# Looser order of the bucket sums, and bucket positions kept as two bf16 parts, in the scatter stage of a two-layer graph network

## The diff under test

The running positions are kept as two bf16 tiles, `high_part` and `low_part`, counted from the middle of a part so that the two hold them. ScalarE now writes the new high part from PSUM (`head`), VectorE the rest (`move_on`). The count product in PSUM starts from both parts, and the rank product reads both through the bf16 identity instead of `k.base` through the f32 one. The offset of the part is added where the place is made. VectorE adds the sums of `h - 2` instead of `h - 1`, TensorE makes the sums of `h - 1` instead of `h` behind the ranks of a group, the tile numbers are loaded once for four groups, and the rings of `wide` and `high` go from two to four.

```diff
-        wide = c.sb("m_wide", [P, 2, W * P], BF16)
+        wide = c.sb("m_wide", [P, RING, W * P], BF16)
-        high = c.sb("m_high", [STACK, 2, W * P], BF16)
+        high = c.sb("m_high", [STACK, RING, W * P], BF16)
...
             def bring(i, r):
-                g, s = RING * i + r, r % 2
-                wait(sp, members, g - 1)
-                wait(sp, picks, g - 1)
+                g = RING * i + r
+                wait(sp, members, g - RING + 1)
+                wait(sp, picks, g - RING + 1)
...
-                dve.tensor_tensor(place[:, r], spot[:], k.skip[:, items(g)], ALU.add).then_inc(places, 1)
+                dve.scalar_tensor_tensor(place[:, r], spot[:], float(n * PAIRS * ALIGN + HALF), k.skip[:, items(g)],
+                                         ALU.add, ALU.add).then_inc(places, 1)
             def move_on(g, s, n):
-                dve.wait_ge(counted, g + 1)
+                dve.wait_ge(headed, g + 1)
                 wait(dve, ranked, g)
-                dve.tensor_tensor(k.base[:, 1 - s], k.base[:, s], ps_count[:, 0:TILES], ALU.add).then_inc(based, 1)
+                dve.tensor_tensor(low_part[:, 1 - s], ps_count[:, 0:TILES], high_part[:, 1 - s], ALU.subtract).then_inc(based, 1)
...
-            def add(h, s):
-                tiles = load_numbers(nc, mybir.EngineType.DVE, tile_of[:, pairs(h)], TILES - 1)
+            def homes(h, n):
+                return load_numbers(nc, mybir.EngineType.DVE, tile_of[:, bass.ds(h * PG, n * PG)], TILES - 1)
+            def add(h, s, tiles):
...
+                if sums:
+                    skip = 2 if isinstance(top, int) and top == 0 else 0
+                    tiles = homes(top - 2 + skip, RING - skip)
...
-                    if sums and not (isinstance(h, int) and h == 0):
-                        add(h - 1, (r - 1) % 2)
+                        if r >= skip:
+                            add(top + r - 2, r % 2, tiles[PG * (r - skip):])
...
             def count(g, s, n):
-                pe.wait_ge(based, g + n + 1)
+                pe.wait_ge(based, g + 2 * n + 2)
+                pe.matmul(ps_count[:, 0:TILES], k.identb[:], high_part[:, s], start=True, stop=False)
+                pe.matmul(ps_count[:, 0:TILES], k.identb[:], low_part[:, s], start=False, stop=False)
                 for t in range(W):
-                    mm = pe.matmul(ps_count[:, 0:TILES], k.allb[:], hot[:, s, t, 0:TILES], start=(t == 0), stop=(t == W - 1))
+                    mm = pe.matmul(ps_count[:, 0:TILES], k.allb[:], hot[:, s, t, 0:TILES], start=False, stop=(t == W - 1))
             def before(g, s):
-                pe.matmul(rank, k.ident[:], bc(k.base[:, s].unsqueeze(1), [P, W, TILES]), start=True, stop=False)
+                pe.matmul(rank, k.identb[:], bc(high_part[:, s].unsqueeze(1), [P, W, TILES]), start=True, stop=False)
+                pe.matmul(rank, k.identb[:], bc(low_part[:, s].unsqueeze(1), [P, W, TILES]), start=False, stop=False)
...
-                    if sums:
-                        sum_up(i - LAG, r)
+                    h = RING * (i - LAG) + r
+                    if sums and not (isinstance(h, int) and h == 0):
+                        sum_up(h - 1, (r - 1) % RING)
...
+            def head(g, s):
+                act.wait_ge(counted, g + 1)
+                wait(act, ranked, g)
+                act.copy(high_part[:, 1 - s], ps_count[:, 0:TILES]).then_inc(headed, 1)
             def step(i, sums):
                 for r in range(RING):
+                    head(RING * i + r, r % 2)
                     send(i, r)
```

More of the change, by code:

```diff
@@ L44 @@
 FILLS = 7
+HALF = PAIRS * ALIGN // 2
+assert HALF < 2 ** 16
 PB = -(-PAIRS // P)
@@ L587, in _ @@
             link_up(dve.tensor_tensor(need[:], upto[:], need[:], ALU.subtract))
+            link_up(dve.tensor_scalar(k.begin[:], need[:], float(ALIGN), float(HALF), ALU.mult, ALU.subtract))
             for n in range(PARTS):
-                link_up(dve.tensor_scalar(k.begin[:, n], need[:, n], float(ALIGN), float(n * PAIRS * ALIGN), ALU.mult, ALU.add))
-            link_up(dve.tensor_tensor(k.fill_at[:].rearrange("a (r t) -> a r t", r=PARTS), k.begin[0:1], total[0:1, :, 0:TILES], ALU.add))
+                link_up(dve.scalar_tensor_tensor(k.fill_at[:, n * TILES:(n + 1) * TILES], k.begin[0:1, n], float(n * PAIRS * ALIGN + HALF),
+                                                 total[0:1, n, 0:TILES], ALU.add, ALU.add))
             for n in range(PARTS):
@@ L868, in stage_messages0 @@
         chunks = back[:].rearrange("p r q (j d) -> p r (q j) d", j=2)
-        wide_in = [c.sem("m_wide_in0"), c.sem("m_wide_in1")]
+        wide_in = [c.sem(f"m_wide_in{r}") for r in range(RING)]
         members, hots, picks, ranked, read, spots, places, types, masked, summed, rowed, counted = (
@@ L872, in stage_messages0 @@
                                       "summed", "rowed", "counted"))
-        based = c.sem("m_based")
+        high_part = c.sb("m_high_part", [P, 2, TILES], BF16)
+        low_part = c.sb("m_low_part", [P, 2, TILES], BF16)
+        based, headed = c.sem("m_based"), c.sem("m_headed")
         landed = [c.sem(f"m_landed{r}") for r in range(RING)]
@@ L902, in bring @@
             def bring(i, r):
-                g, s = RING * i + r, r % 2
-                wait(sp, members, g - 1)
-                wait(sp, picks, g - 1)
-                sp.dma_start(wide[:, s], group(dsts, g).partition_broadcast(P)).then_inc(wide_in[s], 16)
-                sp.dma_start(high[:, s], group(highs, g).partition_broadcast(STACK)).then_inc(wide_in[s], 16)
+                g = RING * i + r
+                wait(sp, members, g - RING + 1)
+                wait(sp, picks, g - RING + 1)
+                sp.dma_start(wide[:, r], group(dsts, g).partition_broadcast(P)).then_inc(wide_in[r], 16)
+                sp.dma_start(high[:, r], group(highs, g).partition_broadcast(STACK)).then_inc(wide_in[r], 16)
             def fetch(i, r):
@@ L962, in _, with matrices @@
         def _(dve):
-            def matrices(g, s, i):
+            def matrices(g, r, i):
+                s = r % 2
                 wait(dve, summed, g - 1)
-                dve.wait_ge(wide_in[s], 32 * (i + 1))
-                dve.tensor_scalar(member[:, s].rearrange("p w e -> p (w e)"), wide[:, s], k.iota_p[:, 0:1], None,
+                dve.wait_ge(wide_in[r], 32 * (i + 1))
+                dve.tensor_scalar(member[:, s].rearrange("p w e -> p (w e)"), wide[:, r], k.iota_p[:, 0:1], None,
                                   ALU.is_equal).then_inc(members, 1)
@@ L972, in matrices, with results @@
                 wait(dve, ranked, g - 1)
-                dve.tensor_scalar(pick[:, s], high[:, s], k.type_row[:, 0:1], None, ALU.is_equal).then_inc(picks, 1)
-            def results(g, r, i):
+                dve.tensor_scalar(pick[:, s], high[:, r], k.type_row[:, 0:1], None, ALU.is_equal).then_inc(picks, 1)
+            def results(g, r, i, n):
                 s = r % 2
@@ L985, in results @@
                 wait(dve, landed[r], 16 * W * i)
-                dve.tensor_tensor(place[:, r], spot[:], k.skip[:, items(g)], ALU.add).then_inc(places, 1)
+                dve.scalar_tensor_tensor(place[:, r], spot[:], float(n * PAIRS * ALIGN + HALF), k.skip[:, items(g)],
+                                         ALU.add, ALU.add).then_inc(places, 1)
             def move_on(g, s, n):
-                dve.wait_ge(counted, g + 1)
+                dve.wait_ge(headed, g + 1)
                 wait(dve, ranked, g)
-                dve.tensor_tensor(k.base[:, 1 - s], k.base[:, s], ps_count[:, 0:TILES], ALU.add).then_inc(based, 1)
+                dve.tensor_tensor(low_part[:, 1 - s], ps_count[:, 0:TILES], high_part[:, 1 - s], ALU.subtract).then_inc(based, 1)
             def begin(n):
-                wait(dve, based, RING * PER * n + n)
-                dve.tensor_copy(k.base[:, 0], k.begin[:, n]).then_inc(based, 1)
+                wait(dve, based, RING * PER * n + 2 * n)
+                wait(dve, headed, RING * PER * n)
+                wait(dve, ranked, RING * PER * n - 1)
+                dve.tensor_copy(high_part[:, 0], k.begin[:, n]).then_inc(based, 1)
+                dve.wait_ge(based, RING * PER * n + 2 * n + 1)
+                dve.tensor_tensor(low_part[:, 0], k.begin[:, n], high_part[:, 0], ALU.subtract).then_inc(based, 1)
             def choose(i, r):
@@ L1012, in step @@
             def step(i, n, sums):
+                top = RING * (i - LAG)
+                if sums:
+                    skip = 2 if isinstance(top, int) and top == 0 else 0
+                    tiles = homes(top - 2 + skip, RING - skip)
                 for r in range(RING):
                     g = RING * i + r
-                    matrices(g, r % 2, RING // 2 * i + r // 2)
-                    h = RING * (i - LAG) + r
+                    matrices(g, r, i)
                     if sums:
                         choose(i - LAG, r)
-                    if sums and not (isinstance(h, int) and h == 0):
```

(23 more changed lines are left out.)

## What the kernel has to compute

```python
h = jnp.maximum(_layernorm(x), 0.0)
# layer 0: what a node takes from its neighbours
x_col = h[dst]
neigh = x_col * jax.nn.sigmoid(x_col @ Wa_w + Wa_b)
aggr = jax.ops.segment_sum(neigh, src, num_segments=12500)
x = x + jnp.tanh(h @ Wn_w + Wn_b + (aggr @ Wg_w + Wg_b))
# layer 1: softmax attention over the edges into each dst
h = jnp.maximum(_layernorm(x), 0.0)
x = x + attention(h, emb_rel[edge_type_460], src, dst) + h @ loop_weight
```

## Baseline

| What | Value |
|---|---|
| Median of 3 runs (lowest to highest) | 5409.19 us (5407.59 to 5412.15) |
| The profiled execution: its own time, its span | 5430.26 us, 5428.5 us |
| Mean granted TensorE clock | 0.73 |
| Busy share: TensorE, VectorE, ScalarE, GpSimd | 69%, 64%, 49%, 62% |
| Indirect DMAs of the scatter, first to last start | 348.0 to 2641.2 us, 1664 of them |

### Its profile

One profiled execution on the slowest core, in us unless ns is written; L12 is line 12 of the kernel. 1 busy time (PEld: TensorE's weight loads), 2 busy tenths in 40 slices (PEclk: granted clock), 3 DMA queues, 4 the chain that ended last, 5 costly groups with the idle time before them and its releaser, 6 DMA issues. The chain is left out here.

```text
span 5428.5 us, 118933 instructions
## 1 busy us (share of the span) xinstructions
PE 3745.2 (69%) x23756; PEld 2779.1 (51%) x23757; DVE 3453.1 (64%) x10166; ACT 2635.8 (49%) x6674; POOL 3379.9 (62%) x3384
## 2 busy tenths in 40 slices
PE   1366676777777777777665457777777777777774
PEld 1254454666665666666555434444444444444442
DVE  3665556778777777777655665555555555555555
ACT  0111111334333333443564257677777777777774
POOL 2037777677777777777300077777777777777771
PEclk8587878999999999999998755555555555555555
DMA  3565534786687767776555533333333333333334
GB/s 108 124 144 131 116 89 124 182 190 163 161 191 186 170 160 159 160 159 157 148 155 137 128 82 76 76 80 74 74 79 74 74 78 74 77 74 74 79 73 108
DMA packets 585091, 646.65 MB, mean 119 GB/s; under 512 B 109233, under 2 KB 518642, under 8 KB 584632
## 3 DMA queue, kind: packets, MB, share of 16 engines
q1 hardware_dynamic: 413279, 396.10, 31.3%
q0 software_dynamic: 107328, 215.37, 15.5%
q10 hardware_dynamic: 64153, 32.28, 2.4%
HBM read 459.60 MB, written 196.53 MB: 121 GB/s over the span
## 5 line engine op out<-in xcount | busy, mean ns | idle before, releaser
L1154 POOL DMA_INDIRECT message_rows<-m_rows,m_place x1664 | 1727.3, 1038 | 597.9 <-issue 509.7
L1561 POOL DMA_INDIRECT g_rows<-h_rows,g_place x1664 | 1610.8, 968 | 586.6 <-issue 424.1
L1730 PE MATMUL g_ps<-g_rows,g_member 128*128 128x129 f32 x3328 | 1204.8, 494 | 446.4 <-DVE acc L1662 240.9
L1730 PEld LDWEIGHTS g_ps<-g_rows,g_member 128*128 128x128 f32 x3328 | 830.8, 311 | 744.5 <-issue 360.1
L1085 PE MATMUL m_ps_sum<-m_back,m_match 128*128 128x128 f32 x4992 | 685.8, 288 | 463.9 <-ACT m_match L1126 458.4
L1115 ACT COPY m_rows<-m_ps_rows 128x512 f32<-128x512 f32 x416 | 243.6, 585 | 1539.4 <-PE m_ps_rows L1068 956.9
L1085 PEld LDWEIGHTS m_ps_sum<-m_back,m_match 128*128 128x128 f32 x4992 | 607.8, 196 | 528.4 <-issue 377.6
L1800 ACT ACTIVATE g_member<-g_away,g_weight,g_minus 128x128 f32<-128x128 f32 x1664 | 820.1, 493 | 61.0 <-PE g_ps L1730 0.4
L1662 DVE SCALAR_TENSOR_TENSOR acc<-acc,g_shrink,g_ps 128x129 f32 x1664 | 577.6, 347 | 395.9 <-DVE acc L1662 208.8
L1795 ACT ACTIVATE g_away<-iota,dst_cols 128x128 f32<-128x128 f32 x1664 | 644.9, 388 | 0.0
L1010 DVE TENSOR_TENSOR sum_rows<-sum_rows,m_ps_sum 128x128 f32 x1248 | 358.7, 287 | 352.8 <-PE m_ps_sum L1085 206.0
(11 more groups left out here) (275 smaller groups left out, 4796.7 us busy)
## 6 DMA issues: line engine op xcount, KB each, us to landing
m_back<-message_rows SPq DMA_DIRECT2D x1248, 129.0 KB
m_wide<-item_dst SPq DMA_DIRECT2D x416, 128.0 KB
g_wide<-item_dst SPq DMA_DIRECT2D x104, 512.0 KB
message_rows<-zero SPq DMA_DIRECT2D x392, 129.0 KB, 4.8
m_high<-item_high SPq DMA_DIRECT2D x416, 87.0 KB
message_rows<-m_rows,m_place POOLq DMA_INDIRECT x1664
g_rows<-h_rows,g_place POOLq DMA_INDIRECT x1664
pre_rows<-sum_rows ACTq DMA_DIRECT2D x14, 448.0 KB, 6.5
```

The lines of the kernel that those rows point to most:

```text
L1154: pool.indirect_dma_start(k.table_d[:], bass.IndirectOffsetOnAxis(place[:, r, t:t + 1], 0), rows[:, r, t, :], None, bounds_check=SPOTS - 1 ...
L1561: pool.indirect_dma_start(rows[:, r, j, 1:D + 2], None, k.h1_d[:], bass.IndirectOffsetOnAxis(place[:, r, j:j + 1], 0)).then_inc(row_in[r], 16)
L1730: pe.matmul(ps[:, j % BANKS, 0:D + 1], member[:, j % SLOTS], rows[:, r, j, 0:D + 1], start=True, stop=True).then_inc(summed, 1)
```

## Timing with the edit

Run time went up by 2.0%.

The kernel became slower. The change took 5518.82 us (median of 4 runs, 5512.45 to 5522.28) against 5408.99 us before (median of 4 runs); the ratio is 1.0201, with a 95% interval from 1.0183 to 1.0219, or 110 us more. The profiled execution took 5522.28 us with a span of 5520.5 us, 92 us more than the span of before; the profiled execution of before lay 21 us above its own median.

A forecast was written before the change was run, and what follows sets the result against it. The prediction took GpSimd to bound the scatter: 45 us gained there and 5 us in the sums after it, less some 8 us for register loads, made 42 us less, about 5367 us, with a range from 5315 to 5410 us.

The forecast's parts named there:

- new register loads, no longer hidden in a wait, take back some 8 us: Register loads that the change exposes, formerly hidden in a wait: a loss of some 8 us.
- GpSimd is what bounds this stage: Scatter, 348 to 2641 us: GpSimd bounds it, four indirect DMAs per group, 5.51 us for each of 416 groups.
- The bound of 88 us for what can come back: Scatter: only GpSimd's waits for VectorE's places (78.9 us) and ScalarE's rows (9.0 us) can return, at most 88 us.
- the 509.7 us called gaps between two indirect DMAs: GpSimd in the scatter: 509.7 us as its own gaps of 0.3 us between two indirect DMAs, waiting for nobody.
- Taking waits off VectorE: VectorE: the wait for the sums (206.0 us) and most of the wait for wide rows (67.9 us) should go.
- strongest way to the other side: VectorE's next positions wait for ScalarE's copy; 0.1 us more per group gives about 5450 us; slower by over 0.2%: 0.10.
- the 50 us (45 in the scatter and 5 behind it): Gains: 45 us, half of GpSimd's waits in the scatter, and 5 us in the 108 groups of sums after it.

The follow-up runs named there:

- the looser order and the deeper rings alone: Kernel before, with sums of h - 2 added, TensorE's sums one group later and rings of four; three-number loads in adds, f32 positions, bf16 src_tile: 5321.93 us, ratio 0.9875.

## Looking back

### Why the prediction was wrong

The prediction said 5367 us, a gain of 42 us, with 0.78 on faster. The kernel lost 110 us.

**The main cause.** The twelve tile numbers of a step are loaded in one instruction of VectorE's sequencer, ahead of the first matrix of the step, and it stops VectorE for 3.5 us where no other instruction of VectorE runs meanwhile. With three numbers loaded in each add again, and all else of the change kept, the kernel took 5322.3 us, 0.9874 of the time before; the change took 1.0201 of it. The difference, 0.0327 of 5409 us or about 177 us, is what the load at the start of a step costs. The rest of the change brought 68 us; the two together make the 110 us lost. The kernel before with nothing but this load took 5591.2 us, 1.0369 of its time. With the load of twelve moved behind the first match of the step it was 5344.8 us, 0.9922. Where the load stands decides most of it. Whether it is gathered decides the rest, and more so at the bad place: with three numbers loaded ahead of each group's matrices the kernel took 5417.9 us, 1.0052. So the place costs 1.8% with threes and 2.8% with twelve, and the gathering 0.5% at the good place and 1.5% at the bad one.

**The step that failed** is the term "new register loads, no longer hidden in a wait, take back some 8 us": it was 177 us. The prediction saw that loads would come out into the open, and put a price on them from nothing in the rows: it took a load for cheap and left open which queued work would hide it. The price was there to be read. A load of three numbers on VectorE took a median of 756 ns in the trace before, and one ran from 1998.8 to 1999.57 us beneath the matrices of its group, before the add at 2000.61. Four times that in one stretch is some 3 us, once per step, in 77 steps of the scatter and 27 behind it: over 300 us if bare, as an estimate. In the trace of the change the loads took 297 us, and 295 us of it were bare; before it was 41 of 329 us.

**Why 177 us and not 300.** The steps (four groups each) show the room. With the loads in the adds, a group on VectorE was often 4.6 us long, while GpSimd needs 16 issues of about 1.03 us with gaps of 0.3 us for a step, 21.3 us. That leaves VectorE some 3 us of room in four groups. A step of the change had 3.5 us of hole and then 1.7 us of wait for TensorE's sums, which ran at 1.2 GHz after TensorE had stood for 3.9 us. In the third part of the scatter, 104 groups, the step took 22.5 us before, 23.9 us with the change and 21.6 us with the loads in the adds. So 2.3 us of 5.2 came through; the rest vanished in the room. Over the whole scatter that is 175 us, 2400.8 us from first to last indirect DMA against 2225.5 us with the loads in the adds. Behind the scatter, to the last add, the sums took 305 us instead of 275 us, 30 us more. The two traces thus differ by some 200 us; they come from chips on which the kernel before differed by 19 us, which is why the cost is taken from the ratios. How much of it the clock costs by itself was not separated from the hole: no run had one without the other. That three numbers ahead of each group, bare for as long in sum, cost 96 us and not 177 fits a cost of TensorE's long stand, but does not prove it. Moving the load behind the match lowered both, the hole to 2.1 us and the wait for sums to 0.9 us on average, and a step of the third part was then 21.6 us again.

**What was right.** GpSimd is what bounds this stage as long as VectorE keeps up: with the loads in the adds, no wait of GpSimd within the scatter was longer than its usual 0.3 us. The bound of 88 us for what can come back held too. One reading beside it was off: of the 509.7 us called gaps between two indirect DMAs, 31.0 us stand ahead of the first. Taking waits off VectorE brings time back. And the copy by ScalarE in the chain of positions costs no time that was measured. The prediction's strongest way to the other side, 5450 us, named that copy. VectorE waited 38 us for it in the whole trace of the change, and the two parts put alone into the kernel before made it faster, 5349.0 us against 5390.0 us. So the direction of this rival was right by luck: the loss came from the loads.

**What was too small.** The rest of the change is worth 68 us and not the 50 us (45 in the scatter and 5 behind it) that stood in the sum ahead of the loads. In the traces all of it lies in the scatter: 2293.2 us before, 2225.5 us with the loads in the adds. Behind the scatter nothing came back, 274.6 us against 273.2 us. The 68 us come with the looser order and the deeper rings alone, 5321.9 us; with the two parts on top it was 5322.3 us. The two parts alone gained 41 us. The gains overlap: either takes time out of the same chain, and GpSimd's own pace ends both. In the profile with the loads in the adds, GpSimd's waits for places and rows within the scatter were 33 us in place of 88, none longer than 0.3 us.

**What stays open.** In the profiles, the time from the last add to the end was 2514 us before and 2471 us with the change, though nothing of those stages was changed. In the six other kernels it was 2463 to 2479 us, so the trace of before is the odd one. It was taken from an execution 21 us above the median, which would be half of it. The other half is not explained, and no second trace of before exists. What price a load of numbers has by itself is open too, as the last section tells.

### What to carry to other kernels

Loading numbers into registers is work of the engine's sequencer, and the engine's later instructions wait for it. Put a load behind a stretch of instructions that keeps the datapath busy for longer than the load takes and doesn't wait on results just made. Gathering several loads into one at the top of a loop saved little here, 297 us of loads instead of 329 us, and took away the cover. Before moving one, find its row among the sequencer's instructions, multiply it by its count, and look at what runs at that time. Such a hole shows in a profile as idle time ended by "issue" ahead of the same instruction, once per turn of the loop.

### What the runs showed of the hardware

- A load of registers from `pair_row` on VectorE took 0.756 us for three values, 1.408 us for six (the last load of the change) and 2.854 us for twelve, some 0.23 us for each value more. That is no fixed price. The first load of the change, also six values, took 0.903 us, and in the trace of before a load of 16 values from `tile_row` in the second layer took 1.108 us on VectorE. What makes these cheaper was not tested. The Trainium skill, in "DMA: Bandwidth & Descriptors", section "Latency and other measured facts", gives `tensor_load` a floor of about 600 ns and says that the compiler unrolls by four to amortize it. On VectorE no load here was shorter than that. On TensorE it does not hold: 416 loads of four values took a median of 0.333 us. For the loads that the change gathered there was little to amortize: from three values to twelve the time grew 3.8 times.
- A load can run ahead of the datapath. In the kernel with the loads in the adds, a load of 743 ns started at 2008.7 us, right behind the start of the match at 2008.64, and the add came at 2009.63; in the kernel before, the one shown was over before its match had begun. In "Perfetto Trace Analysis", section "Sequencer Loop", the Trainium skill says that the sequencer pushes an engine's instructions into a queue, and that control instructions start executing in its microcode. The trace agrees for these two loads, which ran while earlier instructions of VectorE did. The load of twelve at the top of a step started at 2019.2 us, when VectorE's last instruction had ended at 2018.90. That the queue was empty because each of the instructions ahead had waited for the one before is an inference; the trace does not show the queue.
- A single idle time of 3.9 us on TensorE was followed by 4.5 us at a granted clock of 0.50, the level of 1.2 GHz, with the same twelve products in 2.44 in place of 1.57 us. Behind the shorter idle times of 0.3 to 1 us in the same timeline it stayed at 1.00.
